# The 1x1 products of an attention-like convolution, fed from the two half-precision copies in place instead of from a gathered buffer

**Profiler page.** The page is one execution under the profiler, slowest core; times in us unless marked ns, Lnnn a source line. Parts: engine busy times, 40 slices in busy tenths (PEclk is TensorE's granted clock), DMA queues, the critical chain, the costliest instruction groups (busy, mean ns, idle before and its releaser), DMA issues.

```text
span 324.0 us, 9283 instructions; the slowest of 8 cores (317.5 to 324.0 us)
## 1 busy us (share of the span) xinstructions
PE 286.1 (88%) x4044; PEld 213.2 (66%) x4044; DVE 176.0 (54%) x334; ACT 179.7 (55%) x344; POOL 29.5 (9%) x44
## 2 busy tenths in 40 slices
PE   0988986999888877699999999998899998999983
PEld 1938664887687876666556766666776658656662
DVE  0678130345407694516158935997831358477945
ACT  1455354421356985537777678165656779541741
POOL 5000000111210104000000000230031000000200
PEclk9976886888888686668888999999999999999999
DMA  6999999962447599513244034915905541220006
GB/s 162 329 329 359 344 339 323 349 182 85 146 112 226 181 162 243 243 38 90 72 99 99 4 85 95 207 20 109 294 7 136 120 98 37 63 69 2 0 8 254
DMA packets 25383, 49.56 MB, mean 153 GB/s; under 512 B 3158, under 2 KB 15160, under 8 KB 23168
## 3 DMA queue, kind: packets, MB, share of 16 engines
q1 hardware_dynamic: 24584, 48.60, 52.2%
q10 hardware_dynamic: 504, 0.25, 0.3%
q0 software_dynamic: 256, 0.13, 0.2%
HBM read 30.29 MB, written 4.72 MB: 108 GB/s over the span
## 4 chain that ended last, share of the span: by engine, by line
PE 65%; DVE 14%; ACT 7%; issue 6%; DMA 5%; SPq 1%; POOL 0%; ACTq 0%; DVEq 0%; POOLq 0%
PE bank L850 24%; PE bank L840 7%; PE bank L1073 6%; PE bank L911 4%; ACT xk L1261 3%; PE bank L1096 3%; DMA rotate_sb<-in_rotate 3%; PE bank L735 3%; PE bank L1112 3%; PE bank L993 3%; PE bank L977 3%; PE bank L798 2%; DMA xs<-xl 2%; PE bank L748 2%; DVE o_sb L1670 2%
## 5 line engine op out<-in xcount | busy, mean ns | idle before, releaser
L850 PE MATMUL bank<-xk,T 128*64 128x256 f32 x768 | 103.1, 423 | 2.4 <-ACT xk L1261 2.4
L850 PEld LDWEIGHTS bank<-xk,T 128*64 128x64 f32 x768 | 63.2, 143 | 40.8 <-issue 9.6
L1307 ACT ACTIVATE qks<-bank 64x512 f32<-64x512 f32 x64 | 37.9, 592 | 31.8 <-PE bank L850 31.4
L1601 DVE TENSOR_TENSOR qks<-qks 128x512 f32<-128x512 f32 x32 | 20.5, 688 | 41.6 <-DMA qks<-qks 41.6
L840 PE MATMUL bank<-w,xs 96*128 96x48 f16 x1088 | 34.9, 188 | 6.8 <-issue 4.1
L840 PEld LDWEIGHTS bank<-w,xs 96*128 96x128 f16 x1088 | 32.6, 99 | 10.9 <-issue 7.6
L1261 ACT ACTIVATE xk<-bank 128x480 f32<-128x480 f32 x60 | 32.2, 575 | 10.4 <-PE bank L840 9.7
L1593 DVE COPY xk<-bank 128x480 f32<-128x480 f32 (+1 forms) x52 | 30.3, 623 | 13.5 <-PE bank L840 12.7
L735 PE MATMUL bank<-fh_sb,xt 128*128 128x128 f32 x128 | 19.4, 328 | 7.3 <-DMA xt<-in_x_by_row 7.3
L735 PEld LDWEIGHTS bank<-fh_sb,xt 128*128 128x128 f32 x128 | 19.2, 244 | 7.3 <-issue 7.3
L1073 PE MATMUL bank<-Wm,bd 128*32 128x128 f32 x512 | 19.4, 310 | 2.8 <-issue 2.8
(11 more groups left out here) (130 smaller groups left out, 375.5 us busy)
## 6 DMA issues: line engine op xcount, KB each, us to landing
Wm<-in_mix_w SPq DMA_DIRECT2D x16, 1024.0 KB, 24.9
xt<-in_x_by_row SPq DMA_DIRECT2D x8, 512.0 KB, 10.9
x<-in_x SPq DMA_DIRECT2D x8, 512.0 KB, 5.3
qks<-qks SPq DMA_DIRECT2D x64, 64.0 KB, 2.0
qks<-qks SPq DMA_DIRECT2D x32, 128.0 KB, 2.3
out_y<-x SPq DMA_DIRECT2D x7, 512.0 KB, 5.5
xs<-xh SPq DMA_DIRECT2D x8, 272.0 KB, 6.0
xs<-xl SPq DMA_DIRECT2D x8, 272.0 KB, 6.4
```

Source lines behind the costliest of these rows:

```text
L850: last = nc.tensor.matmul(bank[to][64 * e:64 * e + 64, i * NP:(i + 1) * NP], T[:, g * GC + ch, t, :], xk[:, ch, :, t:t + PB].rearrange("p ...
L1307: last = nc.scalar.activation(dst[e][u % RING][64 * e:64 * e + 64], bank[4 + ty][64 * e:64 * e + 64, :], ACT.Copy)
L1601: last = nc.vector.tensor_tensor(KS[e][u % RING], QQ[e][u % RING], KS[e][u % RING], ALU.mult)
```

**Starting point.**

| what | value |
|---|---|
| time before, median of 3 (lowest to highest) | 326.51 us (325.04 to 328.5) |
| the profiled execution's own time | 326.17 us |
| its span on the slowest core | 324.0 us (all cores 317.5 to 324.0) |
| granted TensorE clock, mean of that core | 0.878 |
| TensorE matmul busy | 286.1 us, 88% |
| ScalarE, VectorE, GpSimd busy | 179.7, 176.0, 29.5 us |
| share of TensorE in the chain that ended last | 65% (the 1x1 products 7%, the filters 24%) |

**Task.**

```python
x = x + fourier_layer(_gn(x), w1, w2)            # 32 x 64 modes mixed over the channels
x = x + conv_layer(_gn(x), ...)
# conv_layer:
q  = conv2d(conv2d(x, q_w, 0), q_dw, 1, groups=c)       # 1x1, then 3x3 by channel
kv = conv2d(conv2d(x, kv_w, 0), kv_dw, 3, groups=2 * c) # 1x1, then 7x7 by channel
k, v = (kv[:, :c], kv[:, c:])
out = unpatchify(ifft2(fft2(patchify(q, 8)) * fft2(patchify(k, 8))).real)
out = layernorm_over_channels(out) * ln_w + ln_b
out = conv2d(out * v, proj_w, 0) + proj_b
```

**Change tried.** The buffer `xs` and everything that fills it are dropped. `xh` and `xl` grow from 32 to 40 rows a strip: 3 rows of the strip above and 5 of the strip below are copied in from the neighbouring partitions, by VectorE for image 0 and by GpSimd for image 1. The 1x1 products read windows from `xh` and `xl` in place. Two strips (64 partitions) make one row tile of TensorE; the weights are block-diagonal in pairs, so one matmul gives 2 x 48 columns; three matmuls accumulate (`xh` with high weights, `xh` with low weights, `xl` with high weights). The sides, rows 0 to 63 and 64 to 127, alternate, each into a bank of its own. A pass has 68 window pairs x 3 products x 2 sides = 408 matmuls of 96 columns, and again 28 fills. The load of `T` for the value channels is cut in four and issued among the swaps of units 1 to 4 of image 0; the last two quarters of image 1 are loaded right after its first two.

```diff
-XR = PS * (RB - 1) + WR
+XR = HQ + WR - PS
...
-WIN = RB * TILES
-PER = BANK // GC
-FILLS = -(-WIN // PER)
+WIN = RB // HL * TILES
+PER = BANK // (2 * GC)
+ROUNDS = -(-WIN // PER)
+FILLS = 2 * ROUNDS
+WBD = 2 * NCH
...
-XS_LOADS = [4 if hl < HL // 2 else 3 for hl in range(HL)]
-XS_LAST = [min(HL - 1, (PS * ((min(PER * r + PER, WIN) - 1) // TILES) + WR - 1 - PAD) // HQ) for r in range(FILLS)]
-XS_GROUP = [[hl for hl in range(HL) if (XS_LAST[r - 1] if r else -1) < hl <= XS_LAST[r]] for r in range(FILLS)]
...
+V_LOADS = (1, 2, 3, 4)
...
-        w16 = sb(ctx, "w16", [3 * C, NCH], F16)
+        w_hi = sb(ctx, "w_hi", [P, WBD], F16)
+        w_lo = sb(ctx, "w_lo", [P, WBD], F16)
...
-        xs = sb(ctx, "xs", [3 * C, TILES, XR, PS], F16)
+        xh = sb(ctx, "xh", [P, TILES, XR, PS], F16)
+        xl = sb(ctx, "xl", [P, TILES, XR, PS], F16)
+        sb(ctx, "gap5", [P, TILES * PS // 2 * (PS * (RB - 1) + WR - 2 * XR)])
         x1 = [sb(ctx, f"x1_{i}", [P, PIX]) for i in range(B)]
-        halves = ExitStack()
-        xl = sb(halves, "xl", [P, TILES, HQ, PS], F16)
-        sb(halves, "gap3", [P, 8 * BANK - TILES * HQ * PS // 2])
-        xh = sb(halves, "xh", [P, TILES, HQ, PS], F16)
-        halves.close()
...
+            t = t[:, :, PAD:PAD + HQ, :]
...
+        def edges(t):
+            above = [(slice(2 * C, 4 * C), slice(0, 2 * C)), (slice(C, 2 * C), slice(2 * C, 3 * C))]
+            return ([(t[to, :, 0:PAD, :], t[frm, :, HQ:HQ + PAD, :]) for to, frm in above] +
+                    [(t[to, :, PAD + HQ:XR, :], t[frm, :, PAD:PAD + XR - PAD - HQ, :]) for frm, to in above])
...
-        def sp_xs(sp, b, d):
-            if d:
-                sp.wait_ge(pw_filled, b * (G * FILLS) + G * FILLS * d)
-            def load(s, src, a, z, hl):
-                sp.dma_start(xs[s * C:(s + 1) * C, a:z, PAD + hl * HQ:PAD + (hl + 1) * HQ, :],
-                             src[GROUP[hl] * C:(GROUP[hl] + 1) * C, a:z, :, :]).then_inc(xs_in[hl], 16)
-            first, n, twice = HL // 2, b * 2 + 2 * d, (2,) if d else ()
-            sp.wait_ge(xh_made, n + 1)
-            for hl in range(first):
-                load(0, xh, 0, XH_SPLIT, hl)
-            sp.wait_ge(xh_made, n + 2)
-            for hl in range(first):
-                load(0, xh, XH_SPLIT, TILES, hl)
-                for s in twice:
-                    load(s, xh, 0, TILES, hl)
-            for hl in range(first, HL):
-                for s in (0, *twice):
-                    load(s, xh, 0, TILES, hl)
-            sp.wait_ge(xl_made, b + d + 1)
-            if b + d > 0:
-                sp.wait_ge(xl_made_pool, b + d)
-            sp.wait_ge(pads_zero, n + 2)
-            for hl in range(HL):
-                load(1, xl, 0, TILES, hl)
...
-            if not last:
-                sp_xs(sp, b, 1)
+                if not last and u in V_LOADS:
+                    ch = C // len(V_LOADS)
+                    k = ch * V_LOADS.index(u)
+                    sp.dma_start(T[:, 2 * C + k:2 * C + k + ch, :, :], toep_v[:, 2 * PP * k:2 * PP * (k + ch)].rearrange(
+                        "p (c t n) -> p c t n", c=ch, t=2)).then_inc(toep_in, 16)
...
-            for h, landed in enumerate((y_in, basis_in[2])):
+            for h, landed in enumerate((y_in, basis_in[2], basis_in[3], x1_in[1][0])):
                 sp.wait_ge(landed, 16)
                 sp_x(sp, 1, h)
-            sp.wait_ge(xs_zero, 2)
-            sp_xs(sp, 0, 0)
-            for h in range(X_HALVES // 2, X_HALVES):
-                sp_x(sp, 1, h)
-            sp.dma_start(T[:, 2 * C:3 * C, :, :], toep_v.rearrange("p (c t n) -> p c t n", c=C, t=2)).then_inc(toep_in, 16)
...
+        def pool_zero(pool):
+            for t in (xh, xl):
+                for part in (t[:, 0, :, 0:PAD], t[:, PB, :, PAD:PS]):
+                    nc.gpsimd.memset(part, 0.0).then_inc(edges_zero, 1)
+            pool.wait_ge(edges_zero, 4)
+            for t in (xh, xl):
+                for part in (t[0:C, :, 0:PAD, :], t[3 * C:4 * C, :, PAD + HQ:XR, :]):
+                    nc.gpsimd.memset(part, 0.0).then_inc(edges_zero, 1)
+            pool.wait_ge(edges_zero, 8)
+        def pool_edges(pool):
+            pool.wait_ge(xh_made, 4)
+            pool.wait_ge(xl_made, 2)
+            pool.wait_ge(xl_made_pool, 1)
+            for n, (to, frm) in enumerate(edges(xh) + edges(xl)):
+                nc.gpsimd.tensor_copy(to, frm).then_inc(edges_pool, 1)
+                pool.wait_ge(edges_pool, n + 1)
...
-                pool.wait_ge(xs_copied, 2 * HL)
+                pool.wait_ge(edges_dve, 2)
...
+        def pe_pw(b, d, g, r):
+            pe = nc.tensor
+            if g == 0 and r == 0:
+                if d:
+                    pe.wait_ge(edges_pool, 8)
+                else:
+                    pe.wait_ge(edges_dve, 2)
+                    pe.wait_ge(edges_zero, 8)
+            for side in range(2):
+                pw_bank_free(b, d, g, 2 * r + side)
+            n = min(PER, WIN - PER * r)
+            for k in range(n):
+                rb, p = divmod(PER * r + k, TILES)
+                for step, (x, w) in enumerate(((xh, w_hi), (xh, w_lo), (xl, w_hi))):
+                    for side in range(2):
+                        rows = slice(64 * side, 64 * side + 64)
+                        last = nc.tensor.matmul(pw_bank(d, 2 * r + side)[:, k * 2 * GC:(k + 1) * 2 * GC],
+                                                x[rows, p, PS * rb:PS * rb + WR, :].rearrange("k r c -> k (r c)"),
+                                                w[rows, g * 2 * GC:(g + 1) * 2 * GC], start=(step == 0), stop=(step == 2))
+                        if k == n - 1 and step == 2:
+                            last.then_inc(pw_filled, 1)
...
-                act.wait_ge(inv_filled, (i - 1) * UNITS + UNITS - 2)
+                act.wait_ge(pw_filled, G * FILLS)
...
-        def pw_out(d, r):
+        def pw_out(d, f):
+            r, side = divmod(f, 2)
             n = min(PER, WIN - PER * r)
-            return (xk[:, :, :, :].rearrange("p c r t -> p c (r t)")[:, :, PER * r:PER * r + n],
-                    pw_bank(d, r)[:, 0:n * GC].rearrange("p (k c) -> p c k", c=GC))
+            return (xk[:, :, :, :].rearrange("p c (j s q) t -> p s c j (q t)", j=2, s=2)[:, side, :, :, PER * r:PER * r + n],
+                    pw_bank(d, f)[:, 0:n * 2 * GC].rearrange("p (k j c) -> p c j k", j=2, c=GC))
...
-        def dve_xs(dve):
+        def dve_edges(dve):
             dve.wait_ge(xh_made, 2)
-            for hl in range(HL):
-                for a, z in ((0, PB), (PB, TILES)):
-                    nc.vector.tensor_copy(xs[2 * C:3 * C, a:z, PAD + hl * HQ:PAD + (hl + 1) * HQ, :],
-                                          xh[GROUP[hl] * C:(GROUP[hl] + 1) * C, a:z, :, :]).then_inc(xs_copied, 1)
+            dve.wait_ge(xl_made, 1)
+            for t in (xh, xl):
+                for to, frm in edges(t):
+                    last = nc.vector.tensor_copy(to, frm)
+                last.then_inc(edges_dve, 1)
...
-            nc.vector.tensor_copy(w16[:, :], wf[:, :]).then_inc(w16_chain, 1)
+            nc.vector.tensor_copy(w_hi[:, :], wf[:, :]).then_inc(w16_chain, 1)
             dve.wait_ge(w16_chain, 2)
-            nc.vector.tensor_tensor(w16[2 * C:3 * C, :], wf[2 * C:3 * C, :], w16[2 * C:3 * C, :],
-                                    ALU.subtract).then_inc(w16_chain, 1)
+            nc.vector.tensor_tensor(w_lo[:, :], wf[:, :], w_hi[:, :], ALU.subtract).then_inc(w16_chain, 1)
```

More of the change, by code:

```diff
@@ L135 @@
 T_DVE = [1]
-FILL_W = [int(n) for n in np.cumsum([0, 2 * C, 1, NCH])]
+FILL_W = [int(n) for n in np.cumsum([0, 2 * C, 1, WBD])]
 T_ACT = [f for f in range(T_FILLS) if f not in T_DVE]
@@ L277, in build @@
         turning.close()
[L278 to L281, removed]
+        fill_sb = sb(early, "fill_sb", [P, FILL_W[-1] + 7])
+        tq, tapscale_sb, wf = (fill_sb[0:rows, a:z] for rows, a, z in zip((2 * TAPS, 2 * TAPS, P), FILL_W, FILL_W[1:]))
+        sb(early, "gap0", [P, M1 // 4 * 4 * C - FILL_W[-1] - 7])
         fh_sb = sb(early, "fh_sb", [P, 2 * NKY])
@@ L317, in build @@
         xk = sb(ctx, "xk", [P, GC, RB, TILES])
-        xs = sb(ctx, "xs", [3 * C, TILES, XR, PS], F16)
+        xh = sb(ctx, "xh", [P, TILES, XR, PS], F16)
+        xl = sb(ctx, "xl", [P, TILES, XR, PS], F16)
+        sb(ctx, "gap5", [P, TILES * PS // 2 * (PS * (RB - 1) + WR - 2 * XR)])
         x1 = [sb(ctx, f"x1_{i}", [P, PIX]) for i in range(B)]
-        halves = ExitStack()
-        xl = sb(halves, "xl", [P, TILES, HQ, PS], F16)
-        sb(halves, "gap3", [P, 8 * BANK - TILES * HQ * PS // 2])
-        xh = sb(halves, "xh", [P, TILES, HQ, PS], F16)
-        halves.close()
         qks = sb(ctx, "qks", [P, 4 * RING, BANK])
-        sb(ctx, "xh_tail", [P, 8 * BANK + TILES * HQ * PS // 2 - 4 * RING * BANK])
+        sb(ctx, "gap6", [P, 8 * BANK + TILES * HQ * PS // 2 - 4 * RING * BANK])
         QQ, KS = ([[qks[:, 4 * i + 2 * k + e] for i in range(RING)] for e in range(2)] for k in range(2))
```

(57 more changed lines are left out.)

**After the run.** The kernel now needs 2.9% more time.

The changed kernel takes 335.89 us (median of 4 runs, 334.5 to 338.17), the kernel before 327.34 us beside it (4 runs): ratio 1.0286, 95% interval 1.023 to 1.0341. It is 8.6 us slower. The profiled execution of the changed kernel took 334.5 us, its span on the slowest core is 332.3 us (324.0 before).

A forecast was written before the change was run, and what follows sets the result against it. TensorE was taken to bound the passes, with the copies no longer limiting. Second and fourth pass 3.0 us each, third 1.5 us, less 2.5 us at the first, gave 5.0 us slower: 331.5 us, range 324 to 339 us.

The forecast's parts named there:

- The copies stay 28 and are no longer the limit.: In each pass of 1x1 products: copies out of PSUM stay 28 and stop bounding it; TensorE's 10.2 to 12.2 us does.
- The step of TensorE: In the 1x1 passes: 96-column matmuls on alternating sides step at 25 to 30 ns, 11.2 us a pass in the middle.
- row tiles run side by side: On TensorE: 64-row products with 128 columns step at 74 ns against 136 ns whole-array, so alternating sides overlap.
- The second and the fourth pass: 1x1 products before the filters: each of these two passes was to take 3.0 us more.
- The third: Third pass of 1x1 products: already held up by banks, so it was to pay only 1.5 us.
- GpSimd's eight edge copies: Edge rows copied ahead of the third pass: some 6.5 us plus short waits, just done before it starts.
- The first pass: First pass of 1x1 products: about 12 us instead of 13.6 us, starting 1 us earlier, 2.5 us back.
- The stalls laid to the gathered buffer: In the first pass before: its 13.6 us held stalls while the gathered buffer arrived; afterwards nothing is awaited.
- The strongest way to the other side: In the passes: loads hide behind the other side's matmul, 20 ns steps, 322.5 us; faster by over 1% had chance 0.2.

**Why the prediction was wrong.**

The kernel went the way that was forecast, to the slower side, and 335.89 us lies in the range given (324 to 339 us), but the size was off: 5.0 us over the 326.51 us of before was forecast, and 9.4 us over these came, or 8.6 us over the 327.34 us measured beside it.

**The main cause of the measured outcome** is how the products are laid into PSUM. A round of 30 products fills two banks side by side; both are full only at its end, both copies begin then, and on a ring of four banks the round after next waits for the slower one. Two rounds then cost 0.84 us of products, 0.67 us of VectorE's copy and 0.16 us of signalling, 1.67 us, although TensorE needs 1.28 us for their 60 matmuls and VectorE 1.3 us for its two copies. 14 rounds at 0.83 us are 11.7 us; with start and end, and one round whose two fills ScalarE copies both (0.5 us more), a pass takes 13.4 to 14.2 us instead of 9.5 to 10.2 us. Two runs show it from both sides: the kernel before, with only the order of its matmuls changed so that banks fill in pairs, took 335.2 us against 318.44 us unchanged on the same chip, its last three passes 12.9 to 13.4 us long; the changed kernel with only the ring deepened from four banks to eight took 317.34 us against the same 318.44 us. Eight banks in the kernel before brought its passes from 43.0 to 42.1 us in sum, in the changed kernel from 53.6 to 46.6 us. At a granted clock of 1.00 two fills took 0.59 us before, 0.76 us when the kernel before fills in pairs and 0.83 us in the changed kernel; over the 14 pairs of a pass that is 8.2, 10.6 and 11.7 us. So of 3.5 us a pass, 2.4 us come from the pairs on the ring of four and 1.1 us from TensorE's longer round. With a ring deep enough for both, that longer work is what remains: with eight banks the last three passes take 28.0 us in the kernel before and 35.7 us in the changed one (cores 4 to 7 of each), part of it breaks of 0.7 and 0.85 us whose cause stays open.

**The step that failed** is the prediction's "The copies stay 28 and are no longer the limit." Their number stayed, and so nearly did their length; but it counted only the busy time of each engine, and not the way round a bank: fill, copy, fill again. That each fill now stays open for a whole round, twice as many matmuls in time as before, was in the diff (`pw_bank(d, 2 * r + side)`, one signal for each side at the end of the round), and the ring of four was in the kernel. Written out from rows of before it would have been, as an estimate, 0.6 to 0.8 us of products, about 0.2 us, 0.6 us of copy and about 0.2 us back for two rounds. In place of "no longer the limit" the runs showed that the way round a bank is the limit: 1.67 us for two rounds, and TensorE and VectorE both idle for part of it.

**The step of TensorE** was wrong too, and hid part of this. The prediction took 30.0 ns for 48 columns, from 140 matmuls in 4.21 us, as TensorE's pace, added the further columns, halved it for the two row tiles and came to 25 to 30 ns a matmul, 11.2 us a pass. Where nothing held it back, 48 columns took 25 to 26 ns and the alternating tiles 21.8 ns for 96 columns: 8.9 us of products in a pass, against 7.1 us before. With these the same sum would have come to 1.8 us more a pass instead of 3.0 us, further from the 3.9 us measured: that the forecast came as near as it did is in part luck, since one miss covered part of the other. The 30.0 ns were an average over waits: within a bank the matmuls started 25 ns apart, and from one bank to the next 74 to 135 ns, because the ring of four was the limit in the kernel before already; with eight banks it made all 272 in 7.25 us. The Trainium skill, in TensorEngine Tiling (Array Packing), section Instruction Overhead, states an overhead of about 60 cycles for each matmul, so that one of few columns takes as long as one of 60; by that an estimate for 48 columns at 2.4 GHz is 25 ns. The 25 to 26 ns measured agree. At 1.2 GHz the same rule would give 50 ns, an estimate, and there the trace differs: at a granted clock of 0.50 in the first pass before, 48 columns took 40 ns. That row tiles run side by side held: by the prediction's own estimate of 20 ns for 48 columns, two matmuls of 96 columns one after the other would take 80 ns, and they took 43.6 ns. The evidence given for it was read with the clock mixed in: the 74 ns for 64 rows and 128 columns stood at a granted clock of 0.81, the 136 ns beside it at 1.00, where the 64-row ones take 62 ns (32 in 1.99 us, in the changed kernel with eight banks).

**Point by point.** The second and the fourth pass were forecast 3.0 us longer each; they are 3.9 and 4.0 us longer. The third was forecast 1.5 us longer, since banks held it up already; it is 4.0 us longer: the old waits did not take in the new ones, as each round now has its own. GpSimd's eight edge copies were forecast at 6.5 us and done in time; they ran from 221.12 to 226.62 us, ahead of the pass at 227.79 us, and cost nothing. The first pass was forecast 1.6 us shorter and to start 1 us earlier. It does not start earlier: from the first of ScalarE's float16 writes it is 14.9 us on both slowest cores. Before, it started 0.09 us after the first load of `xl` into the gathered buffer had landed, on all eight cores; but ScalarE's copy of the last tap products ended only 0.5 us before that start on the slowest core, and in the changed kernel it is this copy that releases the pass, on all eight. So the wait that was dropped had another close behind it. The pass is 0.3 us longer. The stalls laid to the gathered buffer were mostly none: one break of 0.3 us ended as a load landed, and the two long ones, idle for 1.0 and 1.7 us, ended at nothing that the profile shows; the rest was the step of 40 ns at the lower clock. In the changed kernel the breaks of that kind are 0.5 and 0.35 us long, and TensorE waits for banks at every second round instead, with some 0.34 us between starts. In place of that a gain came which was not forecast: the granted clock in that pass rose from 0.62 to 0.81, and the filters up to the second pass take 2.0 us less. In sum the four passes are 12.1 us longer, these filters 2.0 us and the time ahead of the first pass 2.4 us shorter, and the end 0.5 us longer: 8.3 us between the spans, where 5.0 us had been added up.

**The strongest way to the other side** was that a load hides behind the other side's matmul, with a step of 20 ns and 322.5 us. Its first half happened: the step is 21 ns. The time did not follow, since TensorE's step does not set the pass.

The Trainium skill says in TensorEngine Tiling (Array Packing), section Gotcha 1: PSUM Pressure, that row tiling raises the pressure on PSUM, since different row tiles write to different banks. The trace agrees, and puts a price on it: with four banks the changed kernel's passes take 53.6 us, with eight 46.6 us.

**What to carry to other kernels.**

Before a matmul is split into tiles that write different banks, write out the way round one bank: the time to fill it, the way to the copy, the copy, the way back; divided by the rounds that the ring is deep, that is the pace, whatever the busy times say. A fill made two at a time doubles the first term, so the ring has to deepen with it. And an average step over many fills can hold short waits for banks: take an engine's own pace from within one fill, or from the first fills, which meet free banks, and take both sides of a comparison at the same granted clock.

**What the runs showed of the hardware that was not expected.**

The granted clock fell inside a pass when only the order of the fills was changed. The kernel before, filled in pairs, ran at 1.2 GHz for most of the last 7.8 us of its fourth pass (granted clock 0.51) after rounds of 40 matmuls with waits of 0.3 to 0.4 us between them, and the filters behind it ran on at the lower clock (6.72 us for the first 32 records instead of 4.20 us). The changed kernel, with 60 matmuls at a time and waits of mostly 0.24 us, kept 1.00 in its third and fourth pass. Of the 17 us that this order cost, 10.9 us lie in the passes, themselves partly at the lower clock, and 6.0 us in the filters right behind the second, the third and the fourth (2.1, 1.4 and 2.5 us). The lower clock cost 48-column matmuls 40 ns a step instead of 25. In the first pass of the kernel before, TensorE stood for 1.0 and 1.7 us between stretches of products, and the granted clock was 0.62; with the gathered buffer gone it was 0.81. On another chip it was 1.00 with the buffer gone and 0.50 with it, in the kernel before with eight banks. What exactly lets the clock fall in the one and not in the other was not isolated.
